# A transformer layer in two parts: two banks and later loads for the first row, and another order of work where the parts meet

**Profile.** The page is one execution under the profiler, slowest core; times in us unless marked ns, Lnnn a source line. Parts: engine busy times, 40 slices in busy tenths (PEclk is TensorE's granted clock), DMA queues, the critical chain, the costliest instruction groups (busy, mean ns, idle before and its releaser), DMA issues. The chain is left out here.

```text
span 1732.9 us, 47413 instructions
## 1 busy us (share of the span) xinstructions
PE 1623.4 (94%) x14578; PEld 1371.4 (79%) x14578; DVE 1431.2 (83%) x4938; ACT 1200.7 (69%) x3427; POOL 936.5 (54%) x1256
## 2 busy tenths in 40 slices
PE   5999999999999999999999994699999999999997
PEld 4788888888888888888888873578888888888886
DVE  5888889889888888898888864778888888888884
ACT  3878788787787787877877872465665665666652
POOL 2776777676767676767777761323333344333322
PEclk9999999999999999999999997899999999999998
DMA  5333333333333233333332321000010000000000
GB/s 188 75 77 82 82 77 85 76 80 80 76 81 80 75 84 78 77 83 78 79 81 74 81 52 31 13 1 20 24 34 18 18 18 18 18 18 18 24 21 12
DMA packets 104503, 99.15 MB, mean 57 GB/s; under 512 B 20689, under 2 KB 70610, under 8 KB 104146
## 3 DMA queue, kind: packets, MB, share of 16 engines
q1 hardware_dynamic: 103536, 96.72, 21.8%
q10 hardware_dynamic: 866, 1.26, 0.2%
HBM read 22.41 MB, written 8.39 MB: 18 GB/s over the span
## 5 line engine op out<-in xcount | busy, mean ns | idle before, releaser
L370 ACT ACTIVATE probs<-scores,neg_max 128x256 f32<-128x256 f32 (+1 forms) x1024 | 422.0, 428 | 72.2 <-DVE neg_max L488 69.5
L477 DVE SCALAR_TENSOR_TENSOR turned_ab<-qk_p,bqk_sb,turn_sb 128x512 f32<-128x512 f32 x512 | 360.2, 745 | 77.1 <-PE qk_p L593 76.7
L488 DVE CUSTOM_DVE_ANT_0 scores<-scores,mask_sb 128x256 f32<-128x256 f32 (+1 forms) x1024 | 328.7, 394 | 49.1 <-PE scores L630 48.9
L294 POOL TENSOR_TENSOR qk<-turned_ab,swapped_b 128x512 f32<-128x512 f32 x256 | 328.1, 1282 | 33.0 <-DMA swapped_b<-turned_ab 32.9
L301 POOL TENSOR_TENSOR probs<-probs,inv 128x256 f32<-128x256 f32 x256 | 156.9, 613 | 297.0 <-DVE inv L496 296.8
L357 ACT ACTIVATE probs_T<-turned_p 128x768 f32<-128x768 f32 x256 | 207.9, 812 | 96.1 <-PE turned_p L641 89.3
L1218 PEld LDWEIGHTS down<-w_sb,mid 128*128 128x128 f32 x2048 | 247.6, 193 | 30.3 <-DVE acc L1065 14.4
L593 PE MATMUL qk_p<-x_hl,w_hl 128*128 128x256 f32 x1536 | 252.1, 300 | 16.4 <-DVE turned_ab L477 9.6
L1218 PE MATMUL down<-w_sb,mid 128*128 128x128 f32 x2048 | 253.5, 277 | 8.6 <-DVE acc L1065 6.1
L593 PEld LDWEIGHTS qk_p<-x_hl,w_hl 128*128 128x128 f32 x1536 | 200.5, 191 | 51.7 <-issue 23.1
L304 POOL TENSOR_SCALAR probs<-probs,inv 128x256 f32<-128x256 f32 x512 | 238.6, 479 | 0.0
(11 more groups left out here) (116 smaller groups left out, 2532.7 us busy)
## 6 DMA issues: line engine op xcount, KB each, us to landing
swapped_b<-turned_ab SPq DMA_DIRECT2D x1024, 64.0 KB, 2.0
x_in<-in_x SPq DMA_DIRECT2D x32, 128.0 KB, 2.2
x_res<-in_x SPq DMA_DIRECT2D x32, 128.0 KB, 2.3
x<-x_new SPq DMA_DIRECT2D x32, 128.0 KB, 1.9
xb<-x SPq DMA_DIRECT2D x16, 256.0 KB, 2.8
xr<-x SPq DMA_DIRECT2D x16, 256.0 KB, 3.0
out<-fin SPq DMA_DIRECT2D x64, 64.0 KB, 1.7
w_sb<-in_w SPq DMA_DIRECT2D x2, 1024.0 KB, 9.0
```

The costliest lines, as they stand in the source:

```text
L294: pool.tensor_tensor(qk[row.parity][:, side, 2 * j:2 * j + 2, :], turned_ab[n % 4][:, 0, :, :], swapped_b[n % 4][:, :, :], ALU.add).then_i ...
L370: last = act.activation(probs[u % 4][:, h, at:at + keys], scores[u % 2][:, h, at:at + keys], ACT.Exp, scale=-1.0, bias=neg_max[u % 4][:, t ...
L477: last = dve.scalar_tensor_tensor(out=turned_ab[n % 4][:, :, c, :], in0=part, scalar=bqk_sb[:, col:col + 1], in1=turn_sb[:, side, :, :], o ...
L488: last = dve.tensor_tensor_reduce(s, s, mask_sb[:, COLS - keys:COLS], -1.0, 3.0e38, ALU.add, ALU.min, neg_max[u % 4][:, t, h:h + 1])
```

**Starting point.**

| | before |
|---|---|
| profiled execution, its own time | 1735.87 us |
| its span | 1732.9 us |
| TensorE busy | 1623.4 us (94%) |
| VectorE busy | 1431.2 us (83%) |
| ScalarE busy | 1200.7 us (69%) |
| GpSimd busy | 936.5 us (54%) |
| mean granted clock of TensorE | 0.984 |

**Reference program.**

```python
x = x + layernorm(attn(layernorm(x)))   # 32 rows of 256 tokens, D=128; 16 heads of 64, rotary, causal
x = x + layernorm(ffn(layernorm(x)))

# attn(x): proj = x @ W_in.T + b_in; q, k rotated; softmax(q k / 8, causal) v; @ W_out.T + b_out
# ffn(x): the first axis (32) is now the sequence, the second (256) the batch
hn = layernorm(x, ln1_w, ln1_b)
q, k, v = split(hn @ in_proj_w.T + in_proj_b)        # 16 heads of 8
x1 = x + attention(q, k, v, causal over 32) @ out_proj_w.T + out_proj_b
hn2 = layernorm(x1, ln2_w, ln2_b)
rp = softmax(hn2 @ router_w.T)                       # 8 experts
gates = one_hot(top_k(rp, 2)) * weights
y = sum over e of (gelu(hn2 @ w1[e]) * gates[e]) @ w2[e]
return x1 + y
```

**Modification.**

- First part: the constants (mask, biases, output weights) are loaded by the sync queue behind the projection weights, not by ScalarE's. The second part's weights are loaded two transfers at a time in row 1's step, no longer ahead of the first row. The odd projections of row 0 go to a second bank (the first half of turned_p), so the product of the biases waits for the row's last rotation. GpSimd, not VectorE, makes the low half of the value weights.
- Last row: the two output products are made in parts, for pairs 0 to 4, 5 and 6, and 7, in two banks; only the last part follows the copy of the last heads.
- First chunks: the two inverse roots of the first layer norm come from one power on twice as many elements (in all chunks). The keys of chunks 0 and 1 are spread by VectorE. The zeroes of v_x are written later. Chunk 0 turns its values, does its attention and its output product earlier, and uses the banks down for the output product and the transposes; chunk 1's step begins with the transposes of chunk 0.

```diff
+        def projection_bank(row, n):
+            return turned_p[:, 0:512] if first_row(row) and n % 2 else qk_p[:, :]
+        def out_bank(row, t):
+            return qk_p if is_last(row) and t == 1 else side_p
...
                     if n == 0 and b.static and b.number() == -2:
                         for part in range(3):
                             load_weights(part)
-                    if n == 0 and b.static and b.number() == -1:
-                        second.load(sp)
+                        for dst, src in ((mask_sb[:, :], masks), (bv_sb[:, :], bias_v), (bout_sb[:, :], bias_out),
+                                         (wout_sb[:, :, :], w_out)):
+                            sp.dma_start(dst, src).then_inc(const_loaded, 16)
...
                         swap_halves(b + 1, n)
+                    if b.static and b.number() == 1 and n < 6:
+                        second.load(sp, n)
...
+            def split_low_values():
+                of = slice(2 * FEATS, 3 * FEATS)
+                pool.wait_ge(w_hi, 3)
+                pool.tensor_tensor(w_hl[:, LO, of], wqkv_sb[:, of], w_hl[:, HI, of].bitcast(F32), ALU.subtract).then_inc(w_lo_values, 1)
...
             def sum_bias():
                 pe.wait_ge(const_loaded, 16 * 4)
+                pe.wait_ge(turned, PAIRS)
...
             def project_qk(row, n):
-                wait(pe, turned, row.count(8, n))
+                bank = projection_bank(row, n)
+                wait(pe, turned, row.count(8, n - 1 if first_row(row) else n))
...
+            def out_product(row, t, pairs):
+                pe.wait_ge(heads_done, row.count(PAIRS, pairs[-1] + 1))
+                for p in pairs:
+                    last = pe.matmul(out_bank(row, t)[:, 0:D], heads_T[row.parity][:, p, 128 * t:128 * t + 128],
+                                     wout_sb[:, p, :], start=p == 0, stop=p == PAIRS - 1, skip_group_check=True)
+                return last
...
+                    ending = is_last(b) and s == STEPS - 1
+                    if ending:
+                        wait(pe, out_step, b.count(6, -4))
+                        out_product(b, 0, range(0, 5))
...
                         weigh_values(before, m)
+                    if s == 0 and is_last(before) and not b.exists():
+                        for t in range(TILES):
+                            out_product(before, t, range(PAIRS - 1, PAIRS)).then_inc(out_ready, 1)
...
                     side(2 * s)
+                    if ending:
+                        pe.wait_ge(turned, b.count(8, 8))
+                        out_product(b, 1, range(0, 5))
                     if b.exists():
                         turn_probs(b, 2 * s + 1)
+                    if ending:
+                        for t in range(TILES):
+                            out_product(b, t, range(5, PAIRS - 1))
...
+            def roots_of_two(variance, row):
+                pool.tensor_tensor(root1[:, 0, :], variance, eps_ct[:, :], ALU.add).then_inc(ln1_root, 1)
...
+                pool.tensor_tensor(root1[:, 2, :], root1[:, 0, :], eps_ct[:, :], ALU.mult).then_inc(ln1_root, 1)
...
+                pool.tensor_tensor(root1[:, 1, :], root1[:, 2, :], variance, ALU.add).then_inc(ln1_root, 1)
...
+                pool.tensor_tensor(root1[:, 3:5, :], root1[:, 0:2, :], half_neg[:, :, :], ALU.pow).then_inc(ln1_root, 1)
...
+            def spread_keys(row):
+                dve.wait_ge(k_ready, row.count(1, 1))
+                wait(dve, s_ready, row.count(4, 0))
+                for n in range(4):
+                    dve.tensor_scalar(k_x[:, :, n, :], bank[BANK["k"]][:, :].rearrange("p (c s) -> p c s", c=CC),
+                                      hm_sb[:, 1, n:n + 1], bias_x[:, 1, n:n + 1], ALU.mult, ALU.add).then_inc(k_spread, 1)
...
-                        if nxt.static and nxt.number() == 0:
+                        if is_chunk(nxt, 0):
                             split_w1()
+                            spread_keys(nxt)
...
                         normalise(acc[i.parity], mv2, root2[:, 1, :], z2).then_inc(ln2, 1)
+                        if is_chunk(nxt, 1):
+                            spread_keys(nxt)
...
                     if k == 0:
+                        if is_chunk(i, 1):
+                            transposes("t2", z2, lambda: pe.wait_ge(ln2, m.count(4, 4)), t2_ready, m, i)
                         if i.exists():
                             pe.wait_ge(q_spread, i.count(4, 4))
                             pe.wait_ge(k_spread, i.count(4, 4))
                             score(i, (0, 1))
-                        if m.exists():
+                        if m.exists() and not is_chunk(i, 1):
                             transposes("t2", z2, lambda: pe.wait_ge(ln2, m.count(4, 4)), t2_ready, m, i)
...
+                    if k == 5 and is_chunk(i, 0):
+                        attend(i)
                     if k == 5 and nxt.exists():
                         transposes("t1", z1, lambda: pe.wait_ge(ln1, nxt.count(4, 3)), t1_ready, nxt, i)
                     if k == 5 and i.exists():
...
+                        if is_chunk(i, 0):
+                            project_attended(i)
+                        else:
+                            attend(i)
```

More of the change, by code:

```diff
@@ L163, in attention_part @@
         w_lo = sem("w_lo")
+        w_lo_values = sem("w_lo_values")
         bias_ready = sem("bias_ready")
@@ L201, in unit, with first_row, is_last @@
             return b + (u + ahead) // PAIRS, (u + ahead) % PAIRS
+        def first_row(row):
+            return row.static and row.number() == 0
+        def projection_bank(row, n):
+            return turned_p[:, 0:512] if first_row(row) and n % 2 else qk_p[:, :]
         def side_row(job, b):
             return b + SIDE_ROW[job]
+        def is_last(row):
+            return row.static and row.number() == ROWS - 1
+        def out_bank(row, t):
+            return qk_p if is_last(row) and t == 1 else side_p
         def wait_side_free(pe, b, place):
@@ L305, in weigh @@
                 last.then_inc(weighed, 1)
+            def split_low_values():
+                of = slice(2 * FEATS, 3 * FEATS)
+                pool.wait_ge(w_hi, 3)
+                pool.tensor_tensor(w_hl[:, LO, of], wqkv_sb[:, of], w_hl[:, HI, of].bitcast(F32), ALU.subtract).then_inc(w_lo_values, 1)
             def step(b):
+                if b.static and b.number() == -1:
+                    split_low_values()
                 for s in range(STEPS):
@@ L475, in turn @@
                     col = side * PAIRS + 2 * j + c
-                    part = qk_p[:, c * COLS:(c + 1) * COLS].unsqueeze(1).to_broadcast([128, 2, COLS])
+                    part = projection_bank(row, n)[:, c * COLS:(c + 1) * COLS].unsqueeze(1).to_broadcast([128, 2, COLS])
                     last = dve.scalar_tensor_tensor(out=turned_ab[n % 4][:, :, c, :], in0=part, scalar=bqk_sb[:, col:col + 1],
@@ L502, in add_bias @@
                 dve.wait_ge(out_ready, row.count(2, t + 1))
-                dve.tensor_tensor(att[:, t, :], side_p[:, 0:D], ball_sb[:, t, :], ALU.add).then_inc(out_step, 1)
+                dve.tensor_tensor(att[:, t, :], out_bank(row, t)[:, 0:D], ball_sb[:, t, :], ALU.add).then_inc(out_step, 1)
             def finish(row):
@@ L592, in project_qk @@
                     for i, (of_w, of_x) in enumerate(TERMS):
-                        last = pe.matmul(qk_p[:, c * COLS:(c + 1) * COLS], w_hl[:, of_w, at:at + 128],
+                        last = pe.matmul(bank[:, c * COLS:(c + 1) * COLS], w_hl[:, of_w, at:at + 128],
                                          x_hl[row.parity][:, of_x, :], start=c == 0 and i == 0, stop=c == 1 and i == 2,
@@ L596, in project_qk @@
                 last.then_inc(qk_ready, 1)
+            def out_product(row, t, pairs):
[4 more added lines that the diff above has]
+                return last
             def side_job(job, row):
                 if job[0] == "o":
[L600 to L605, removed]
+                    out_product(row, int(job[3]), range(PAIRS)).then_inc(out_ready, 1)
                 elif job[0] == "x":
@@ L661, in side @@
                     job = SIDE_JOB[place]
-                    if job and side_row(job, b).exists():
+                    if job and side_row(job, b).exists() and not (job[0] == "o" and is_last(side_row(job, b))):
                         if job == "v0" and b.static and b.number() == -1:
-                            pe.wait_ge(w_lo, 3)
+                            pe.wait_ge(w_lo_values, 1)
                         wait_side_free(pe, b, place)
@@ L724, in __init__, with load @@
         self.loaded = ctx.enter_context(nc.semaphore("second_loaded"))
-    def load(self, engine):
+    def load(self, engine, part):
         n = self.ins
         for dst, src in ((self.id_sb[:, :], n["identity"]), (self.m32_f[:, :, :], n["mask32"]), (self.hm_sb[:, :, :], n["head_masks"]),
[L729 to L732, removed]
```

(82 more changed lines are left out.)

9 lines of the change are left out of this document (3 added, 6 removed).

**Predicted.** TensorE and VectorE were taken to bound the steady rows and chunks, a single chain of waits three short stretches. Gains of 6 + 3 + 1.1 + 1 + 1, about 12 us, less 1 us for loads, gave 1721 us, between 1716 and 1727.

**After the run.** Faster: a run takes 0.7% less time than it did.

The changed kernel takes 1720.7 us (median of four runs, 1719.5 to 1723.6) against 1732.35 us for the kernel before in the same comparison: a ratio of 0.993, with a 95% interval from 0.9918 to 0.9942. The prediction was 1721 us, in a range from 1716 to 1727 us.

A forecast was written before the change was run, and what follows sets the result against it.

The forecast's parts named there:

- The first row: Row 0's projections: with two banks, five waits of 1.50 us ahead of the first scores go; 6 us gained in all.
- The bias product behind the last rotation: First row: the bias product must now wait for the last rotation, giving back about 0.5 us.
- The output products: Last row: only the last pair of each product stays behind the last heads, about 0.7 us pushed back; 3 us gained.
- The roots from one power: First chunk: one wider power in place of two and three fewer small steps cut VectorE's 3.70 us wait by about 1.1 us.
- chunk 0's keys on VectorE: First chunk: the keys' spread, 2.79 us on ScalarE with TensorE waiting, moves to the then free VectorE; 1 us gained.
- The end of chunk 0: First chunk's output product comes earlier, but the second chunk's keys follow it on VectorE; only 1 us gained.
- The loads in row 1: Row 1: 2 MB of the second part's weights share the queue of its swaps; 1 us lost.
- the case that these loads hold everything up: Row 1: loads delay swaps, GpSimd and probabilities, 9 us each, half the gains hidden: 1742 us; slower overall given 0.02.

**Why the prediction was right.**

The change made the kernel 10 to 12 us faster (1720.7 against 1732.35 us, ratio 0.993; in a second comparison 0.9945), and 1721 us was forecast. The main cause is the first part of the kernel: the first row's projections in two banks, with the second part's weights out of the way of its swaps, are worth 6.9 us, and the last row's output products in parts 3.2 us. Less what was lost in the rows between, that is 9.5 to 10.0 us when the second part begins.

- **The first row, forecast 6 us: 6.9 us measured.** The step reckoned that TensorE would no longer wait five times 1.50 us, once for each projection, until VectorE had emptied the one bank. With one bank put back, the row's own step began at 38.86 us, and with two at 32.11 us, so the second bank is what brings it. (Counted from the first projection, which began 0.4 us earlier in one profile and 0.1 us in the other, the gain is 6.5 and 6.8 us.) But it does so in full only beside the later loads, which the forecast treated as a cost and not as part of the gain. With the loads put back ahead of the first row, the swaps took up to 6.1 us to land and not 2.1, GpSimd's first addition came at 21.85 and not at 17.03 us, VectorE stood 4.42 us for a free buffer, and the step began at 36.91 us. The kernel took 1728.08 us with either of the two undone. The two effects are not to be added: each removes the limit that stands behind the other. The Trainium skill says of one queue of a DMA engine that descriptors start in order (DMA: Bandwidth & Descriptors, section Two DMAs through the same engine are not ordered). By that rule the swaps stand behind the weights, and the trace agrees, with landings of up to 6.1 us against 2.1 us.
- **The bias product behind the last rotation, forecast as 0.5 us given back: 0.3 us.** From the first scores to the row's step the kernel before took 10.95 us and the changed one 11.26 us.
- **The output products, forecast 3 us: 3.2 us.** In the last row only the last pair's share of them stays behind the last heads. Between the store of row 29 and the start of the second part the lead grew from 6.4 to 9.5 us in one profile and from 6.8 to 10.0 us in the other. With the products whole again, the last addition came 5.67 us later, and 3.2 us of that is the products'; the rest was there at row 29 or is longer value products.
- **The roots from one power, forecast 1.1 us, and chunk 0's keys on VectorE, forecast 1 us: 1.1 us, and 0.8 to 1.0 us,** at the places where they act. VectorE's wait for the roots fell from 3.70 to 2.69 us, and chunk 0's first score product was 11.6 us ahead after 10.6 us at its normalised values.
- **The end of chunk 0, forecast 1 us: this step failed.** It made chunk 0's output product earlier, and the forecast took 1 us for that although the next chunk's keys come behind it on VectorE. The product did come much earlier: from the second part's first load, the accumulator, on which the second normalisation works, was ready after 38.3 us in one profile and 39.5 us in the other, and not after 45.9 us. But the next chunk's scores wait for its keys, which now stand on VectorE behind the second normalisation. The lead fell from 11.6 to 11.3 us in one profile and from 11.9 to 10.2 us in the other by the first expert product. All profiles together say the same: from chunk 0's first score product to the first expert product, the second part as before took 35.95 and 36.80 us, and the changed one 36.2 to 38.1 us in five profiles, 37.2 us in the mean. With only the second chunk's keys back on ScalarE it was 35.4 us, and the kernel took 1719.86 us, against 1723.06 us for the changed one on the same chip. The second chunk's scores began at the lower level of TensorE's clock in the kernel before as well (its first eight score products took 1.91 us, as they did in the changed kernel), so the level itself is not new.
- **The loads in row 1, forecast as a loss of 1 us: too dear.** The lead fell from 6.9 us at the first row's step to 6.4 us at the store of row 29 in one profile, and only to 6.8 us in the other. With the loads put back ahead of the first row, a loss of 0.3 us remained over the same way, so at most about 0.2 us can be laid to the loads. For the case that these loads hold everything up, the forecast gave 1742 us; its own terms, two loads of 9.0 us each and half of 12 us gained, give about 1744 us. Nothing of the kind was seen. The 1 MB loads took a median of 5.2 us to land where they had taken 9.0 us.

So part of the closeness is luck, errors that cancel: the first row brought 0.9 us more and the loads cost 0.8 us less than forecast, while the end of chunk 0 brought 1.3 to 2.7 us less. By parts of the kernel, 8 us were forecast for the first, which brought 9.5 to 10.0 us, and 3.1 us for the second, of which the times resolve nothing. The last addition is 12.8 us ahead in one profile and 11.4 us in the other. Behind the last chunk's second normalisation TensorE's granted clock was 0.54 and then 0.58 in the trace before, and 0.68 and 0.73 in the changed kernel's first trace; about 1 us of that profile's lead arose there, which no part of the change explains. The same old second part took 608.3 us from the first expert product to the last addition in the kernel before and 605.1 us behind the changed first part. With the whole second part put back as it was, the ratio was 0.9936, which these runs cannot tell from the changed kernel: what roots and chunk 0's keys bring, the second chunk's keys seem to give back.

**What to carry to other kernels.**

When a wait on the one path is taken away, look for the next resource on it, and price both together: at the first row's step, a second bank was worth 6.75 us with the transfers out of the way and about 2 us with them in it (3.7 us at the first scores; behind them that profile lost time to a lower clock), and moving the transfers alone was worth 0.2 us. In a stretch where the pipeline fills, work moved to another engine must be placed by what that engine does just then: the same spread of keys on VectorE helped in chunk 0, when it was free, and hurt in chunk 1, when it stood behind a normalisation. A lead of 6.4 to 7.6 us in the middle of such a chain is worth only what its last consumer can take.

**What the runs showed of the hardware.**

- The six matmuls of one projection took 1.65 us or 0.97 us in the first 35 us of a run, and which of them got the longer time differed between profiles of almost the same code: the one behind the first scores took 0.97 us in one profile of the changed kernel and 1.65 us in the other. Where two projections and two value products all ran long (mean granted clock 0.58 and 0.61 between 21 and 33 us, against 0.86 and 0.89), the row's step began 12.5 and 12.7 us after the first scores and not 10.9 to 11.3 us.
- In the kernel before, the first six projections took 1.62 to 1.65 us each, and the same matmuls 0.97 us later on, although the profile gives a granted clock of 1.00 for all of that stretch. In a start-up stretch the duration of a known shape told more than that column.
- Chunk 1's scores ran at a granted clock of 0.50 for 4 us (the lower of TensorE's two levels, 1.2 GHz) after TensorE had waited: 2.83 us for the second normalisation, then 0.66 us of products, then 2.64 us for the keys in one profile. The granted clock was 1.00 between 1086 and 1088 us, 0.67 in the next 2 us and 0.50 from 1090 us on. The Trainium skill gives 1.2 GHz as the array's clock when it is idle (TensorE: Matmul & The Clock Gate, Part 1, What's actually happening), and the trace agrees: the level fell in this stretch with little work.
- From its first load to its last addition the second part took 671.9 and 674.5 us in two profiles of the same old code, and 671.3 to 673.5 us in five of the same new code. A change of under 1 us there cannot be read from one trace of each kernel.
